# A new order for the prologue of a fused feed-forward, attention, feed-forward kernel

### What is the reference?

```python
def ffn(x, gate_w, gate_b, w1, w2, w3, sw1, sw2, sw3):      # 8 experts of 176 columns, top 2, 1 shared expert
    scores = sqrt(softplus(x @ gate_w.T))                   # the router
    _, idx = top_k(scores + gate_b, 2)
    cw = einsum('tk,tke->te', take_along_axis(scores, idx, 1), one_hot(idx, 8))
    y = sum(((silu(x @ w1[e].T) * (x @ w3[e].T)) * cw[:, e:e+1]) @ w2[e].T for e in range(8))
    return y + (silu(x @ sw1.T) * (x @ sw3.T)) @ sw2.T      # the shared expert has no router weight
x = x + 0.5 * ffn(layernorm(x), ...)
x = x + attention(layernorm(x), ...)                        # 16 heads, causal, ALiBi, RMS norms
x = x + 0.5 * ffn(layernorm(x), ...)
```

### Which lines change?

It loads the first half of x block by block and the columns of the shared tiles by two loads of their own on ScalarE's queue; the small loads go behind the weights. VectorE normalises the first half too. GpSimd casts the shared columns and most of the rest. The first tile stands before the transposes of the second half, the second tile before the router's matmuls, and the third before the router's transposes. Their silus run before the router's operations on ScalarE, which loads its function table twice more.

```diff
-            sp.dma_start(x[:, 0:HB, :], x_in[0:HT, :]...).then_inc(s_x[0], 16)
-            sp.dma_start(x[:, HB:, :], x_in[HT:, :]...).then_inc(s_x[1], 16)
+            for b in range(HB):
+                sp.dma_start(x[:, b, :], x_in[b * P:(b + 1) * P, :]).then_inc(s_x0[b], 16)
+            sp.dma_start(x[:, HB:, :], x_in[HT:, :]...).then_inc(s_x1, 16)
+            sp.dma_start(stage_a[:, :, 0:JS], w_up_a[:, 0:JS]...).then_inc(s_in_a, 16)
+            sp.dma_start(stage_b[:, :, 0:JS], w_up_b[:, 0:JS]...).then_inc(s_in_b, 16)
             for dst, src in ((gw[:, :, :], gate_w...), (gb[:, :], gate_b),
                              (q_w_sb[:, :], q_w), (k_scale[:, :], k_w), (y_scale[:, :], y_w)):
                 sp.dma_start(dst, src).then_inc(s_small, 16)
-            sp.dma_start(stage_a, w_up_a...).then_inc(s_in_a, 16)
-            sp.dma_start(stage_b, w_up_b...).then_inc(s_in_b, 16)
             load_down()
...
+            pool.wait_ge(s_in_as, 16)
+            pool.tensor_copy(up_a[:, :, JS:J], stage_a[:, :, JS:J]).then_inc(s_cast_p, 1)
+            pool.wait_ge(s_in_bs, 16)
+            pool.tensor_copy(up_b[:, :, JS:J], stage_b[:, :, JS:J]).then_inc(s_cast_p, 1)
+            pool.wait_ge(s_in_a, 16)
+            pool.tensor_copy(up_a[:, 1, 0:JS], stage_a[:, 1, 0:JS]).then_inc(s_cast_p, 1)
             pool.wait_ge(s_in_b, 16)
-            pool.tensor_copy(up_b[:, 0, 0:J], stage_b[:, 0, :]).then_inc(s_cast_b0, 1)
+            for c in range(CC):
+                pool.tensor_copy(up_b[:, c, 0:JS], stage_b[:, c, 0:JS]).then_inc(s_cast_p, 1)
...
+            act.dma_start(stage_a[:, :, JS:J], w_up_a[:, JS:J]...).then_inc(s_in_as, 16)
+            act.dma_start(stage_b[:, :, JS:J], w_up_b[:, JS:J]...).then_inc(s_in_bs, 16)
             act.preload_act_table_set("natural_log_exp_and_others")
             norm_factors(0)
-            row_shifts(0)
-            normalise(0)
+            stream_hi(0)
+            act.wait_ge(s_in_a, 16)
+            act.activation(up_a[:, 0, 0:JS], stage_a[:, 0, 0:JS], ACT.Copy).then_inc(s_cast_a, 1)
             norm_factors(1)
-            stream_hi(0)
+            act.preload_act_table_set("silu_and_others")
+            silu(0, 0)
             stream_hi(1)
-            act.wait_ge(s_in_a, 16)
-            act.activation(up_a[:, 0, 0:J], stage_a[:, 0, :], ACT.Copy).then_inc(s_cast_a, 1)
+            silu(0, 1)
             copy_logits(0)
-            act.activation(up_a[:, 1, 0:J], stage_a[:, 1, :], ACT.Copy).then_inc(s_cast_a, 1)
+            silu(0, 2)
+            act.preload_act_table_set("natural_log_exp_and_others")
             ffn(0)
...
-            for m in range(2):
-                norm_stats(m)
-            normalise(1)
-            prepare_small()
-            stream_lo(0)
-            stream_lo(1)
-            dve.wait_ge(s_in_b, 16)
-            dve.tensor_copy(up_b[:, 1, 0:J], stage_b[:, 1, :]).then_inc(s_cast_b1, 1)
+            block_stats(0)
+            block_moments(0)
+            normalise(0)
+            block_stats(1)
+            stream_lo(0)
+            block_moments(1)
+            prepare_small()
+            normalise(1)
+            stream_lo(1)
             ffn(0)
...
+                if f == 0:
+                    up(*units[0])
+                    transpose_stream(1)
+                    up(*units[1])
+                    logits()
+                    up(*units[2])
+                    logits_by_token()
+                else:
+                    logits()
+                    logits_by_token()
                 for step in range(2 * JT + LAG):
                     d = step - LAG
-                    if step < 2 * JT:
+                    if step < 2 * JT and (f or step >= UP_FIRST):
                         up(*units[step])
                     if d == 0:
                         combine_rows()
...
             transpose_stream(0)
-            transpose_stream(1)
             ffn(0)
```

More of the change, by code:

```diff
@@ L134, in macaron_kernel @@
                         for t in (pT_hi, pT_lo))
-        lgT = flat[0:2 * E, T:2 * T]
+        lgT = sq[:, :, :].rearrange("p b d -> p (b d)")[0:2 * E, 0:T]
         bn = sb("bn", [P, TB, 6])
@@ L181, in y_sums @@
             return ps[:, halves[0] if last_head else X_BANK[0], cells]
-        s_x = [sem(f"s_x{i}") for i in range(2)]
+        s_x0 = [sem(f"s_x0{b}") for b in range(HB)]
+        s_x1 = sem("s_x1")
+        s_in_as, s_in_bs = sem("s_in_as"), sem("s_in_bs")
         s_small = sem("s_small")
@@ L193, in macaron_kernel @@
         s_out = sem("s_out")
-        s_cast_b0 = sem("s_cast_b0")
+        s_cast_p = sem("s_cast_p")
         s_zeroed, s_const = sem("s_zeroed"), sem("s_const")
@@ L210, in macaron_kernel @@
         s_whi, s_wphi = sem("s_whi"), sem("s_wphi")
-        s_gw, s_qs, s_lg1, s_cast_b1 = sem("s_gw"), sem("s_qs"), sem("s_lg1"), sem("s_cast_b1")
+        s_gw, s_qs, s_lg1 = sem("s_gw"), sem("s_qs"), sem("s_lg1")
+        s_xn_first = sem("s_xn_first")
         s_bn, s_mv, s_xn, s_xTlo = sem("s_bn"), sem("s_mv"), sem("s_xn"), sem("s_xTlo")
@@ L251, in macaron_kernel @@
         WEIGHTED = 2 * (JT - SHARED)
+        JS = (JT - SHARED) * P
+        UP_FIRST = 3
         def weighted(d):
@@ L258, in weighted_before, with stream_bank @@
             return WEIGHTED * f + min(max(0, d - SHARED), WEIGHTED)
+        def stream_bank(m):
+            return 6 if m < 2 else 2 * (m % 2)
         def ab_slot(u):
@@ L325, in load_down_tail @@
                 sp.dma_start(stage_d[0:JTAIL, JT - 1, :], w_down[(JT - 1) * P:, :]).then_inc(s_in_d, 16)
-            sp.dma_start(x[:, 0:HB, :], x_in[0:HT, :].rearrange("(b p) c -> p b c", p=P)).then_inc(s_x[0], 16)
-            sp.dma_start(x[:, HB:, :], x_in[HT:, :].rearrange("(b p) c -> p b c", p=P)).then_inc(s_x[1], 16)
+            for b in range(HB):
+                sp.dma_start(x[:, b, :], x_in[b * P:(b + 1) * P, :]).then_inc(s_x0[b], 16)
+            sp.dma_start(x[:, HB:, :], x_in[HT:, :].rearrange("(b p) c -> p b c", p=P)).then_inc(s_x1, 16)
+            sp.dma_start(stage_a[:, :, 0:JS], w_up_a[:, 0:JS].rearrange("(c p) j -> p c j", p=P)).then_inc(s_in_a, 16)
+            sp.dma_start(stage_b[:, :, 0:JS], w_up_b[:, 0:JS].rearrange("(c p) j -> p c j", p=P)).then_inc(s_in_b, 16)
             for dst, src in ((gw[:, :, :], gate_w.rearrange("(c p) e -> p c e", p=P)), (gb[:, :], gate_b),
@@ L331, in _ @@
                 sp.dma_start(dst, src).then_inc(s_small, 16)
-            sp.dma_start(stage_a, w_up_a.rearrange("(c p) j -> p c j", p=P)).then_inc(s_in_a, 16)
-            sp.dma_start(stage_b, w_up_b.rearrange("(c p) j -> p c j", p=P)).then_inc(s_in_b, 16)
             load_down()
@@ L402, in _ @@
             pool.memset(cw_col[:, TB * E:P], 0.0).then_inc(s_const, 1)
+            pool.wait_ge(s_in_as, 16)
[4 more added lines that the diff above has]
+            pool.tensor_copy(up_a[:, 1, 0:JS], stage_a[:, 1, 0:JS]).then_inc(s_cast_p, 1)
             pool.wait_ge(s_in_b, 16)
-            pool.tensor_copy(up_b[:, 0, 0:J], stage_b[:, 0, :]).then_inc(s_cast_b0, 1)
+            for c in range(CC):
+                pool.tensor_copy(up_b[:, c, 0:JS], stage_b[:, c, 0:JS]).then_inc(s_cast_p, 1)
             pool.wait_ge(s_in_d, 32)
             pool.tensor_copy(down[:, :, :], stage_d[:, :, :]).then_inc(s_cast_d, 1)
-            pool.wait_ge(s_cast_b0, 1)
-            pool.wait_ge(s_cast_b1, 1)
+            pool.wait_ge(s_cast_p, 5)
             dist = alibi[:, 1, :]
@@ L500, in row_shifts @@
                 act.wait_ge(s_rstd, m + 1)
-                act.wait_ge(s_nm, m // 2 + 1)
+                act.wait_ge(s_nm, m // 2)
                 for b in range(HB):
@@ L506, in normalise @@
             def normalise(m, blocks=range(HB)):
-                act.wait_ge(s_shift, m // 2 + 1)
+                act.wait_ge(s_shift, m // 2)
                 for b in blocks:
@@ L517, in stream_hi @@
                     act.wait_ge(s_xtr, CC * m + c + 1)
-                    act.activation(xT_hi[:, c, half_columns(m % 2)], ps[:, 2 * (m % 2) + c, :], ACT.Copy)\
+                    act.activation(xT_hi[:, c, half_columns(m % 2)], ps[:, stream_bank(m) + c, :], ACT.Copy)\
                         .then_inc(s_xThi, 1)
@@ L523, in copy_logits, with silu @@
                 act.activation(lgT[:, 0:HT], ps[0:2 * E, G_BANK, :], ACT.Copy).then_inc(s_lg0, 1)
+            def silu(f, u):
+                g = 2 * JT * f + u
+                act.wait_ge(s_a, g + 1)
+                need(act, s_m, g - SRING + 1)
+                act.activation(ff_s[:, g % SRING, :], ps[:, A_BANKS[ab_slot(u)], :], ACT.Silu).then_inc(s_silu, 1)
             def ffn(f):
@@ L551, in ffn @@
                 for step in range(2 * JT + LAG):
-                    g = 2 * JT * f + step
-                    if step < 2 * JT:
-                        act.wait_ge(s_a, g + 1)
-                        need(act, s_m, g - SRING + 1)
```

(74 more changed lines are left out.)

### Where does the old version spend its time?

One profiled execution on the slowest core, in us unless ns is written; L12 is line 12 of the kernel. 1 busy time (PEld: TensorE's weight loads), 2 busy tenths in 40 slices (PEclk: granted clock), 3 DMA queues, 4 the chain that ended last, 5 costly groups with the idle time before them and its releaser, 6 DMA issues.

```text
span 713.1 us, 13639 instructions
## 1 busy us (share of the span) xinstructions
PE 669.5 (94%) x4468; PEld 623.4 (87%) x4468; DVE 514.9 (72%) x1218; ACT 456.3 (64%) x1022; POOL 300.4 (42%) x192
## 2 busy tenths in 40 slices
PE   4999967999999999999999999999999999589996
PEld 3788866889999999999999999999999997568885
DVE  6745563567787967878697787868778797875454
ACT  5434454677786777877677786867778675444332
POOL 3455425345353543545344444534535330204442
PEclk9999997999999999999999999999999999899999
DMA  6283000000010000000000000000000000108400
GB/s 198 69 242 98 1 1 22 2 23 8 23 31 9 23 7 22 10 27 22 7 22 7 22 29 7 22 7 22 7 0 7 8 1 1 48 0 207 120 29 30
DMA packets 18319, 25.78 MB, mean 36 GB/s; under 512 B 2704, under 2 KB 10096, under 8 KB 18288
## 3 DMA queue, kind: packets, MB, share of 16 engines
q1 hardware_dynamic: 18288, 25.38, 12.3%
HBM read 24.26 MB, written 1.11 MB: 36 GB/s over the span
## 4 chain that ended last, share of the span: by engine, by line
PE 81%; DVE 8%; ACT 5%; issue 3%; DMA 1%; POOL 1%; DVEq 0%; SPq 0%; ACTq 0%; POOLq 0%
PE ps L1135 19%; PE ps L1167 14%; PE ps L1116 13%; PE ps L1049 11%; PE ps L1145 8%; PE ps L1082 6%; PE ps L1205 5%; PE ps L1186 4%; DVE pT_lo L900 1%; DVE srow L738 1%; DVE x L956 1%; DVE bn L722 1%; PE ps L1037 1%; ACT srow L600 1%; DMA qT_hi<-cw_dram 1%
## 5 line engine op out<-in xcount | busy, mean ns | idle before, releaser
L900 DVE TENSOR_TENSOR pT_lo<-ps,pT_hi 128x512 fp32r<-128x512 f32 (+1 forms) x192 | 101.7, 551 | 68.1 <-ACT pT_hi L613 68.1
L429 POOL TENSOR_TENSOR sq<-qkv 128x1024 f32<-128x1024 f32 x32 | 60.7, 1897 | 153.4 <-ACT qkv L607 153.4
L607 ACT ACTIVATE qkv<-ps 128x384 f32<-128x384 f32 x128 | 62.5, 489 | 91.2 <-PE ps L1135 89.4
L1116 PE MATMUL ps<-kT,qT_hi 128*128 128x512 f32 (+3 forms) x384 | 109.9, 367 | 5.1 <-DVE qT_lo L905 3.2
L600 ACT ACTIVATE srow<-srow,neg_max 128x128 f32<-128x128 f32 (+7 forms) x128 | 99.0, 774 | 17.8 <-DVE neg_max L889 17.0
L889 DVE CUSTOM_DVE_ANT_0 srow<-ps,alibi 128x128 f32<-128x128 f32 (+7 forms) x128 | 96.3, 752 | 5.2 <-issue 5.1
L435 POOL TENSOR_TENSOR qkv<-qkv,qk_r 128x1024 f32<-128x1024 f32 x32 | 60.7, 1898 | 77.8 <-ACT qk_r L627 77.8
L613 ACT ACTIVATE pT_hi<-ps 128x512 fp32r<-128x512 f32 (+1 forms) x192 | 86.3, 484 | 10.1 <-PE ps L1145 9.2
L1135 PE MATMUL ps<-w_hi,xT_hi 128*128 128x384 f32 x256 | 90.4, 353 | 1.4 <-DVE xT_lo L746 1.4
L1167 PE MATMUL ps<-pT_hi,v_hi 128*128 128x256 f32 x320 | 90.0, 281 | 1.5 <-DVE pT_lo L900 1.5
L1167 PE MATMUL ps<-pT_lo,v_hi 128*128 128x256 f32 x320 | 90.0, 281 | 0.0
(11 more groups left out here) (147 smaller groups left out, 1725.9 us busy)
## 6 DMA issues: line engine op xcount, KB each, us to landing
raw<-w_qkv SPq DMA_DIRECT2D x16, 384.0 KB, 3.0
raw<-w_proj SPq DMA_DIRECT2D x16, 128.0 KB, 2.0
qT_hi<-cw_dram SPq DMA_DIRECT2D x8, 256.0 KB, 5.7
qT_lo<-cw_dram SPq DMA_DIRECT2D x8, 224.0 KB, 4.3
raw<-w_down SPq DMA_DIRECT2D x2, 768.0 KB, 6.4
x<-x_in SPq DMA_DIRECT2D x2, 512.0 KB, 4.0
qT_lo<-cw_dram SPq DMA_DIRECT2D x8, 128.0 KB, 4.3
qT_lo<-cw_dram SPq DMA_DIRECT2D x4, 256.0 KB, 4.1
```

Source lines behind the costliest of these rows:

```text
L429: pool.tensor_tensor(sq[:, :, :], qk, qk, ALU.mult).then_inc(s_sq, 1)
L607: act.activation(qkv[:, tb, :], ps[:, M_BANK + tb % 2, 0:3 * D], ACT.Copy).then_inc(s_row, 1)
L900: dve.tensor_tensor(pair_part(pT_lo, t, b0, nb), chunk_bank(t, c, nb), pair_part(pT_hi, t, b0, nb).bitcast(F32), ALU.subtract).then_inc(s_ ...
L1116: last = pe.matmul(scores[:, k], a[:, par, q], b[:, par, k], start=n == 0, stop=n == 2)
```

### How fast was the old version?

| what | value |
|---|---|
| time, median of three runs | 718.68 us |
| profiled execution: its own time, span | 715.06 us, 713.1 us |
| TensorE busy | 669.5 us (94%) |
| VectorE, ScalarE, GpSimd busy | 514.9, 456.3, 300.4 us |
| TensorE busy, 0 to 10 us / 10 to 15 / 25 to 30 | 0.15 / 4.19 / 3.89 us |

### What was predicted before the run?

Bound: the wait chain through the router until cw_col is ready with five tiles done. Router transposes at 24.5 us, 5 later, put cw_col near 34.8, net about 3 us later: 721.5 us, range 718.4 to 724.6.

### Did it help?

The edit cost 1.1% of the run time.

The changed kernel takes 726.6 us (median; 725.8 to 729.33) beside 718.78 us before: ratio 1.0114, 95% interval 1.0092 to 1.0135, so 7.8 us slower. The profiled execution took 725.8 us with a span of 724.0 us.

The account below looks back on a forecast made before the run.

Parts of the forecast that it names:

- second transposes 14.6 to 16.6: Term for TensorE's transposes of the second half of x: run from 14.6 to 16.6 us, after the first tile.
- the sum: Forecast chain on TensorE from first tile (10 to 13.7 us) to router transposes done at 24.5, then cw_col near 34.8.
- The first half: Start of the chain: no wait for ScalarE's 2.07 us normalising; transposes near 6.5 us, first tile 10 to 13.7.
- The small loads behind the weights: Small loads go behind 1.4 MB of weights, and the second half's normalising waits for them; no separate size given.
- The tiles ahead of the router: After second transposes: second tile to 20 us, router matmuls to 22.3, third tile to 24, router transposes done at 24.5.
- TensorE idle during the router: TensorE, idle for some microseconds before cw_col, cannot make up for the delay.
- The router's own time: From router transposes done at 24.5 us: 11.5 us, perhaps 1 less with less VectorE and GpSimd overlap; cw_col near 34.8.
- the table load: ScalarE's function table load before the first silu leaves the chain, saving about 0.3 us.

### Why was the prediction right in its direction and wrong in its main cost and size?

The forecast was 721.5 us, slower by about 3 us; the kernel became slower by 7.8 us, to 726.6.

**The main cause.** VectorE's normalising of the second half ran beside GpSimd's cast of the down weights and its next two operations. Three of the four VectorE operations stood until GpSimd's operation was over: 5.59 us instead of 1.38, with TensorE idle for 6.0 us before the transposes that wait for them. With that cast held back until the second half was normalised, and nothing else changed, normalising took 1.37 us and the ratio fell from 1.0114 to 1.0040. That trace also had the small loads 1.5 us sooner; the cleaner pair is the two kernels without the wait for the small loads, which differ by GpSimd's held casts alone: 1.0035 with them held against 1.0085, 3.6 us. What blocks whom is stated by the Trainium skill, "SBUF — State Buffer", section "Who interferes with whom": copies, casts and `tensor_scalar` can enter a two-port mode in which VectorE and GpSimd exclude one another, and "whoever issues first gets the shared pair for the whole instruction"; the trace agrees, since a VectorE operation of 0.40 us beside the 2.96 us cast took 3.05 us. It does not agree everywhere: beside a GpSimd `tensor_scalar` of 2.77 us in the kernel before, a VectorE `tensor_scalar` that started after it took 0.67 us instead of 0.20 and was done 1.7 us before it.

**The step that failed** is the term "second transposes 14.6 to 16.6", the transposes of the second half. They ran from 21.07 to 23.01 us; against their start before, 11.60, that is 9.5 us later where the sum allowed 3.0. The change moved the normalising ahead of them into the stretch where GpSimd casts, and the sum had nothing for that (+4.2 us). The rest is a start that came later than the sum needed: with its old 1.38 us, taken beside an idle GpSimd, the normalising would have had to start near 13.1 us, and it started at 15.33. It stood behind the last of the small loads, which landed at 13.72 us, 6.52 us after its issue, where before it took 2.9 us. The first half was late as well (its transposes at 7.45 us, not 6.5; the first tile from 11.29 to 15.1, not 10 to 13.7), but the second half came later still.

**The small loads behind the weights**: the prediction was right that the second half waits for them. Without that wait but with GpSimd's casts as they were, the time was 724.83 us (1.0085, interval 1.0059 to 1.0111), which does not stand clear of the changed kernel. With the casts held, taking the wait away as well moved the ratio from 1.0040 to 1.0035, which is not resolved either. The wait alone was not shown to cost anything; it sent the normalising into one collision rather than another.

**The tiles ahead of the router**: the prediction put them between the second transposes and the end of the router's transposes, 9.9 us instead of the 7.9 of before. 8.5 were measured, since the faster level came during the second tile (0.63 us a matmul, then 0.39 from about 24 us). With two tiles put behind the router alone the ratio was 1.0063 instead of 1.0114, so in the changed kernel the order does cost; in the traces 1.5 us of the 2.2 us gained lie in the next point. With the second half normalised by 13.8 us, all tiles behind the router gave 1.0022 (interval 1.0000 to 1.0044) against 1.0035 (1.0015 to 1.0054) with three ahead: no difference is shown.

**TensorE idle during the router**: the prediction said that it could not make up time there, but not that it loses some. With three tiles done early it had 6.26 us of nothing to do, fell to a granted clock of 0.50, the 1.2 GHz level, and made the next eight matmuls and more at 0.63 us. The transpose of `cw_col` came 1.73 us after `cw_col`, against 0.18 us before. With two tiles left for that time, the idle stretch was 2.63 us and the 0.18 us came back. But with the second half in time and all tiles behind the router, 2.64 us of idling did not spare TensorE the slower level, and the transpose came 1.70 us after `cw_col`. So that the tiles ahead cause this loss is shown for the changed kernel only, and the length of the gap alone does not decide it. The Trainium skill, "TensorE: Matmul & The Clock Gate", section "What's actually happening", has the clock halved after idling and released by activity; the changed kernel's trace agrees, with the 0.50 behind 6.26 idle microseconds.

**The router's own time** was right: the sum used 10.3 us and 10.3 were measured, shorter than the 11.8 of before because GpSimd was done by then (about 1.3 us) and the table load left the chain (0.3 us, as forecast).

**Luck**: two smaller errors nearly cancel, 1.4 us too much for the tiles and 1.5 us not foreseen behind `cw_col`. The direction was not luck, since a late second half stood in the sum; its main cost did not.

**What stays open**: with the second half normalised at 13.6 to 13.8 us instead of 11.54, 0.2% to 0.35% remain over the kernel before. The traces suggest why it still is later, but no run tried it by itself. VectorE computes the second half's moments only after it has split the first half, so they are there at 11.68 us in the kernel without the wait and with the casts held, instead of 8.07. ScalarE's cast of up_a, which is just ahead of the scale factors, holds them up by less than 0.2 us more. Open too is when TensorE falls to its slower level later on: in the trace of the kernel with the cast of the down weights held back, the transpose of `cw_col` came 6.1 us sooner than in the changed kernel, but the span was only 3.3 us shorter, with slow matmuls again near 100 us.

### What carries over to other kernels?

Before an operation of VectorE is moved or delayed, look at what GpSimd does in the stretch where it will land, and price it by rows of that pair: beside the casts, the iota and the affine select here it was the length of GpSimd's operation. A row measured beside an idle GpSimd is only a lower bound. Work pulled ahead of a serial chain leaves the engine empty during the chain, and TensorE can come back from such a gap at half its clock, just where the chain ends (here 1.73 us instead of 0.18). A wait that is taken away only pays if the stretch in front of it is free; here it led into another collision.

### What did the runs show of the hardware that was not expected?

GpSimd's iota (1.08 us) and affine select (1.04 us) held VectorE's `tensor_scalar` as the casts did: 1.11 and 1.27 us instead of 0.40. GpSimd's own `tensor_scalar` did not hold it to its end. In the kernel before, `r_w`, a small operation of the router, ended at 21.44 us and the next operations ran at their usual 0.20 us, while GpSimd's ended at 23.13:

```profile
20.36 2.77 POOL L417 TENSOR_SCALAR alibi<-alibi 128x1024 f32<-128x1024 f32 x1
20.77 0.67 DVE L787 TENSOR_SCALAR r_w<-r_u 128x64 f32<-128x64 f32 x1 [0.74 <-ACT r_u L536]
...
21.47 0.20 DVE L788 TENSOR_SCALAR r_d<-r_w 128x64 f32<-128x64 f32 x1
```

A gap of the same length can end at either clock level. After 2.63 us of idling TensorE went on at the faster level in the kernel with two tiles behind the router; after 2.64 us, in the one with a timely second half and all tiles behind it, it fell to 0.63 us a matmul within 1.2 us of starting again. The granted clock of a profile is best checked against the matmuls: the kernel before shows 1.00 from 15 to 20 us, where its 128x512 matmuls took 0.63 us.

Useful work ahead of the router's matmuls is partly free: in the changed kernel, behind a tile, they took 1.87 us, and 3.77 us in the kernel with a timely second half and no tile ahead of them.
